# Products of constants in three waits of TensorE in a four-layer graph network

### What does this kernel compute?

```python
# layer 0: normalised adjacency (each edge once, plus the identity)
x = _layernorm(x + (d_inv_sqrt * adj * d_inv_sqrt.T) @ (x @ w0) + b0)
# layer 1: a message for each edge, summed by destination, then a gated cell
m = relu(concat([h[src], edge_attr]) @ W1.T + b1) @ W2.T + b2
agg = segment_sum(m, dst)
h_new = (1 - z) * n + z * h            # r, z, n from agg and h
x = _layernorm(h + h + batchnorm(h_new))
# layer 2: attention over edges, 8 heads, softmax per source node
x = _layernorm(x + segment_sum(alpha * v[dest], src))
# layer 3: own product plus the mean over neighbours
beta = x @ wn
x = _layernorm(x + x @ wc + segment_sum(beta[dst], src) / counts + b3)
```

### What was edited?

A helper writes products of the constant node numbers into bank 4 of the accumulators. Each opens and closes its own sum, and nothing reads it: the next real sum there starts afresh. Twelve stand behind the last count, after a wait for the last one-hot tile; twelve behind the last edge product, ahead of the barrier; twelve behind the barrier that closes layer 2; and six and three behind the first and second turned block of the last layer.

```diff
+            def idle_products(n):
+
+                for _ in range(n):
+                    pe.matmul(ps[:, 4, :], node_h[:, 0:P], node_h[:, 0:512], start=True, stop=True)
+
...
                 mm.then_inc(turn_mm, 1)
+            pe.wait_ge(hot_set, GROUPS)
+            idle_products(12)
             pe.wait_ge(main_out, BANKS)
             pe.wait_ge(tail_out, BANKS - 1)
             pe.wait_ge(tail_added, BANKS - 1)
...
             rounds(pe, edge_round, 1, NB)
+            idle_products(12)
             end_phase(pe, 3)
...
             end_phase(pe, 5)
+            idle_products(12)
 
             pe.wait_ge(w_split, 3 * KD)
...
                     turn_block(3 * NB + i, xn, i % 2)
+                    idle_products((6, 3)[i] if i < 2 else 0)
```

### Where does the old version spend its time?

One profiled execution on the slowest core, in us unless ns is written; L12 is line 12 of the kernel. 1 busy time (PEld: TensorE's weight loads), 2 busy tenths in 40 slices (PEclk: granted clock), 3 DMA queues, 4 the chain that ended last, 5 costly groups with the idle time before them and its releaser, 6 DMA issues.

```text
span 1066.4 us, 17500 instructions
## 1 busy us (share of the span) xinstructions
PE 964.7 (90%) x4706; PEld 729.4 (68%) x4707; DVE 784.6 (74%) x1441; ACT 612.2 (57%) x964; POOL 395.7 (37%) x397
## 2 busy tenths in 40 slices
PE   6676995599999999999799999999989999995997
PEld 2343773487777777777586788888867777774885
DVE  4785953499988998998753777683278888897565
ACT  2366531599888889898524033243477777772410
POOL 1343103577777777777432312142000000033160
PEclk9776998799999999999969999999999999997999
DMA  7002415888888888888342000029573222204001
GB/s 276 1 2 112 178 70 192 278 254 261 260 261 263 255 264 262 257 260 257 113 178 99 1 1 1 1 99 341 172 187 71 61 60 61 60 2 158 1 30 49
DMA packets 62578, 152.11 MB, mean 143 GB/s; under 512 B 8240, under 2 KB 25392, under 8 KB 62256
## 3 DMA queue, kind: packets, MB, share of 16 engines
q1 hardware_dynamic: 41392, 82.08, 23.9%
q0 software_dynamic: 21120, 69.22, 21.1%
HBM read 130.30 MB, written 20.97 MB: 142 GB/s over the span
## 4 chain that ended last, share of the span: by engine, by line
PE 61%; POOL 14%; DVE 8%; issue 8%; ACT 4%; DMA 3%; SPq 1%; DVEq 0%; ACTq 0%; POOLq 0%
POOL arena L518 14%; PE ps L327 7%; PE ps L329 7%; PE ps L328 7%; PE ps L1074 6%; PE ps L1086 6%; PE ps L1107 5%; PE ps L1095 5%; PE ps L929 4%; PE ps L832 3%; PE ps L944 3%; DVE arena L1314 2%; DMA arena<-in_attr_t_dram 2%; PE ps L1172 1%; PE ps L1165 1%
## 5 line engine op out<-in xcount | busy, mean ns | idle before, releaser
L518 POOL DMA_INDIRECT arena<-messages_dram,src_i x264 | 254.0, 962 | 147.4 <-issue 135.8
L1440 DVE SCALAR_TENSOR_TENSOR msg_lo<-ps,msg_hi 128x1024 fp32r<-128x1024 f32 x132 | 161.5, 1223 | 9.1 <-ACT msg_hi L684 2.7
L675 ACT ACTIVATE ps<-arena 128x1024 f32<-128x1024 f32 x132 | 135.7, 1028 | 30.8 <-DMA arena<-messages_dram,src_i 17.3
L684 ACT ACTIVATE msg_hi<-ps 128x1024 fp32r<-128x1024 f32 x132 | 134.0, 1015 | 2.5 <-PE ps L929 2.4
L929 PE MATMUL ps<-w1e_hi,attr_hi 128*128 128x512 f32 x264 | 108.6, 411 | 28.3 <-ACT ps L675 26.3
L944 PE MATMUL ps<-msg_hi,oh_edge 128*128 128x512 f32 x264 | 104.6, 396 | 3.2 <-DVE msg_lo L1440 2.0
L929 PE MATMUL ps<-w1e_lo,attr_hi 128*128 128x512 f32 x264 | 103.8, 393 | 0.0
L929 PE MATMUL ps<-w1e_hi,attr_lo 128*128 128x512 f32 x264 | 103.8, 393 | 0.0
L944 PE MATMUL ps<-msg_lo,oh_edge 128*128 128x512 f32 x264 | 103.0, 390 | 0.0
L1561 DVE CUSTOM_DVE_ANT_0 arena<-ps,arena 128x1024 f32<-128x1024 f32 x64 | 78.2, 1222 | 25.5 <-PE ps L1086 19.0
L775 ACT ACTIVATE arena<-ps 128x512 f32<-128x512 f32 x128 | 69.6, 598 | 46.3 <-PE ps L1095 46.2
(11 more groups left out here) (296 smaller groups left out, 2032.4 us busy)
## 6 DMA issues: line engine op xcount, KB each, us to landing
arena<-in_attr_t_dram SPq DMA_DIRECT2D x132, 128.0 KB, 3.9
queries_keys_dram<-stage SPq DMA_DIRECT2D x16, 512.0 KB, 4.9
k_h<-queries_keys_dram SPq DMA_DIRECT2D x16, 512.0 KB, 6.8
arena<-messages_dram,src_i POOLq DMA_INDIRECT x264, 4.1
counts_dram<-arena SPq DMA_DIRECT2D x1, 4096.0 KB, 11.1
turned_counts_dram<-arena SPq DMA_DIRECT2D x8, 512.0 KB, 2.6
arena<-counts_dram SPq DMA_DIRECT2D x1, 4096.0 KB, 15.2
q_h<-queries_keys_dram SPq DMA_DIRECT2D x16, 256.0 KB, 5.2
```

Of the source, the lines that this page charges most:

```text
L518: pool.indirect_dma_start(out=gath[:, u, j * D:(j + 1) * D], out_offset=None, in_=p_dram, in_offset=bass.IndirectOffsetOnAxis(ap=src_i[:, ...
L675: act.activation(pair(u), gath[:, u % SLOTS, :], ACT.Copy).then_inc(seeded, 1)
L684: act.activation(msg_hi[:, u % PAIRS, :], pair(u), ACT.Relu).then_inc(hi_set, 1)
L1440: dve.scalar_tensor_tensor(msg_lo[:, u % PAIRS, :], pair(u), 0.0, msg_hi[:, u % PAIRS, :].bitcast(F32), ALU.max, ALU.subtract).then_inc(lo ...
```

### How long did it take before?

| what | value |
|---|---|
| median of 3 runs | 1064.22 us (1063.69 to 1068.73) |
| the profiled execution, its own time | 1068.54 us |
| its span | 1066.4 us |
| mean granted clock of TensorE | 0.947 |
| busy: PE, DVE, ACT, POOL | 90%, 74%, 57%, 37% of the span |
| chain that ended last: PE, POOL, DVE | 61%, 14%, 8% |
| counts end, first turned block starts | 94.6 us, 100.24 us |
| last edge product ends, first turned sum starts | 526.88 us, 533.17 us |
| layer 2 ends on PE, first three turned blocks of the last layer start | 968.9 us; 974.41, 978.62, 981.39 us |
| the eight constant products of L918 (from 173.92 us) | 3.50 us, at a granted clock of 0.51 |

### Faster or slower?

About level: a run takes 0.25% more time than it did.

The kernel with the products takes 1068.58 us (median of 20 runs, 1066.12 to 1070.83), the kernel before 1065.94 us beside it (20 runs, 1063.69 to 1070.01). The ratio is 1.0025 with a 95% interval of 1.0017 to 1.0033: 2.6 us slower (1.8 to 3.5). Single executions of one kernel lie some 6 us apart, and the two that were profiled happen to be alike, 1068.54 us before and 1068.50 us after. So the two spans show nothing of the 2.6 us, and the traces have to be read stage by stage.

What follows compares the result with a forecast made beforehand. TensorE's waits at three places were taken as bounds that the products leave unchanged, returning only clock: 1064.2 - 0.2 (counts) - 0.2 (edges) - 1.2 (last layer) = 1062.6 us, range 1058.5 to 1065.5.

Steps and rivals of the forecast that it cites:

- All fit into their waits: At TensorE's three waits (5.6, 6.3 and 10.3 us), the added products fit inside, so they add about 0 to the path.
- Twelve cost 5.2 us at half clock and 2.6 us at full clock: Price of twelve added products, taken from the constant products at L918, eight in 3.50 us at half clock.
- The counts give 0.2 us back: Behind the counts, a held clock shortens two sets of turns by 0.9 us each, but ScalarE and VectorE end last: 0.2 us.
- Behind the edges the clock will fall again before the turns, 0 to 0.5 us: Behind the edges, products fill 2.6 of 6.3 us, so the clock falls again before the turns; gain 0 to 0.5 us.
- The last layer gives 1.2 us, at even odds for the clock: In the last layer, ten slow products cost 2.0 us and the third turn 0.5; clock held at about even odds: 1.2 us.
- The slower side: constants at half clock where waits are shorter than profiled, about 1066 us: Strongest way to slower: constants run at half clock in waits shorter than profiled and push turned blocks back, about 1066 us.

### Why was the prediction wrong?

The forecast was 1062.6 us, 1.6 us faster than a reference of 1064.2 us. Measured were 1068.58 us against 1065.94 us, 2.6 us slower (1.8 to 3.5), ratio 1.0025.

**The main cause.** The twelve products behind the counts cost the 2.6 us: alone they made the kernel 1.0025 (1.0015 to 1.0034) of its time before, and the other 33 without them 1.0001 (0.9990 to 1.0012). What is shown of how they cost it: TensorE reached the first of them 3.00 us after the last count, ran all twelve at 1.2 GHz in 5.10 us, and so began the turns 7.94 us behind the last count instead of 5.63. The first product of layer 0 came 1.4 us later, counted from the last count. With 24 products the turns began 10.80 us behind the last count and the kernel was 6.3 us slower; with four, which end inside the wait, the ratio was 1.0000 (0.9989 to 1.0011).

**"All fit into their waits."** This is the step that failed. It put what the products add to the path at about 0: it set 5.2 us of products against a wait of 5.6 us, and took that wait to be open from its first moment. The row of the wait, 5.6 us for the last count block added on GpSimd, names what ended last. It hid that TensorE issued nothing in the first 3.0 to 3.3 us even with work at hand. All six traces with products at this place show it, wide or narrow, 4 or 48 of them. Only 5.6 - 3.0 = 2.6 us were free. The products stand behind a conditional that jumps over the unrolled code of further count rounds, and in the whole change's trace a packet of 16 KiB of TensorE's code came in the gap, from 94.25 to 95.24 us, with the first product at 96.72 us. The Trainium skill, Runtime: NRT & Kernel Launch, Instruction fetch mechanics, states that a taken branch to code that isn't at hand has to fetch it before execution goes on. By that rule the 3 us are such a fetch; the traces agree in that packet, and in that the time is put down to nothing and doesn't depend on the products. A conditional by itself isn't enough, though: the products behind the edges stand behind one of the same form, and there the first product started 0.24 us after the last edge product had (527.95 to 528.19 us), at the moment at which a packet of code only started. By the source that one jumps over 120 products and the one behind the counts over 264, so its target may have been at hand already. No run here took the branch away, so the reason for the 3 us stays argued.

**"Twelve cost 5.2 us at half clock and 2.6 us at full clock."** Right: 5.10 us behind the counts, 2.76 us behind the edges. The Trainium skill, TensorE: Matmul & The Clock Gate, Part 1, gives 426.7 ns from start to start for 512 columns at 1.2 GHz; the trace agrees with 5.10 / 12 = 0.425 us.

**"The counts give 0.2 us back."** They gave back 0.90 us, when the first turns ran at 2.4 GHz (1.04 us instead of 1.94), but out of a start that was 2.31 us later. The clock was back at 0.50 for the first products of layer 0, as before.

**"Behind the edges the clock will fall again before the turns, 0 to 0.5 us."** Right in effect: the degrees behind the turns took 3.62 us as before. The products filled 2.76 us of the wait and 3.6 us stayed empty. The clock reached the first turns and was at 0.50 two microseconds later, in front of six of the eight turned blocks.

**"The last layer gives 1.2 us, at even odds for the clock."** With the products there and behind the edges alone, the clock held through two turned blocks (0.63 and 0.66 us instead of 1.09 and 1.12) and fell ahead of the third and of the products, which is where the 2.0 us were to come from. The two fast blocks were worth nothing, since VectorE was busy 3.8 to 3.9 us of every 4 and released each one. From the last transpose of layer 2 to the first product of the last layer it took 13.25 us, the same as before. In the whole change the clock fell during the first turned block, came back for the second and fell again at 982.1 us, and it took 13.20 us.

**"The slower side: constants at half clock where waits are shorter than profiled, about 1066 us."** This was near the right mechanism. It was given as the strongest way to the slower side, but the range ended below it, at 1065.5 us. It was tied to a wait that shrinks by chance, while the wait's first 3 us were closed in every execution.

**What stays open.** The trace explains 1.4 of the 2.6 us. Twelve products of 16 columns behind the counts, which don't delay the turns (5.60 us), were still 1.0018 (1.0006 to 1.0029), and 48 of them 1.0029 (1.0020 to 1.0038). The same 48 behind the last product were 0.9995 (0.9982 to 1.0008) and in front of the edges 1.0016 (1.0003 to 1.0029). So it isn't the size of the program, and the code that follows seems to have to move. Of this, 0.5 to 1.2 us are seen in one stage of layer 2 in the four traces with 24 or more products added ahead of it, the whole change among them (69.30 us against 68.82). In these four a 16 KiB packet of TensorE's code fell into the 4,096 KB load of the counts, which took 16.6 to 17.0 us; in the seven others none did, and it took 15.1 to 15.5 us. That fits, and isn't shown to be the cause. The rest isn't settled: twelve products behind the counts alone leave this stage as it was (68.85 us) and still cost 1.0025. The times with twelve products of 512 columns and with twelve of 16 don't differ by more than they are uncertain, so how the 2.6 us divide between the late turns and the moved code isn't settled either.

### What carries over to other kernels?

A wait in the profile names only what ended last, and it isn't a hole of that length. Before filling one, ask whether the engine could issue at its start, and size the filling by the rest: here 4 products fitted into 5.6 us and 12 didn't. Look for it behind a conditional over much code: here it cost 3 us behind the counts and nothing behind the edges. Filling a wait to keep the clock can pay only if the clock is still up when the long products begin and if TensorE ends last there; in the last layer neither held, and a higher mean clock (0.957 against 0.947) came with a slower kernel.

### What did the hardware show that was not expected?

- TensorE issued nothing for 3.0 to 3.3 us behind the counts in each trace that had products there, with a 16 KiB packet of its code coming 0.5 to 0.8 us into the gap, while behind the edges the first added product started 0.24 us after the last edge product (527.95 to 528.19 us).
- 48 products of 16 columns behind the counts, 1.45 us of work inside a wait, made the kernel 3.1 us slower (2.1 to 4.0), and behind the last product they made no measurable difference (0.9995, 0.9982 to 1.0008).
- ScalarE's longest wait for a store in layer 2 was 7.9 to 8.2 us in the seven traces with up to twelve products added ahead of it, and 9.0 to 9.7 us in the four with 24 or more, though nothing of that stage was changed. The 4,096 KB load ahead of the store took 15.1 to 15.5 us in the seven, and 16.6 to 17.0 us in the four, where a 16 KiB packet of TensorE's code started inside it.
